# Moving the low parts, the experts' sums and the layer norms of an attention plus mixture-of-experts layer to other engines

**Trace summary.** How to read it: one execution, slowest core, us unless ns; L and a number is a source line. 1 busy time by engine, 2 the same in 40 slices (tenths; PEclk the granted TensorE clock), 3 DMA queues, 4 the chain that set the end, 5 groups by cost and what they waited for, 6 DMA issues and landing times. The chain is left out here.

```text
span 795.5 us, 17270 instructions
## 1 busy us (share of the span) xinstructions
PE 714.6 (90%) x5390; PEld 477.9 (60%) x5390; DVE 626.3 (79%) x1557; ACT 526.3 (66%) x952; POOL 504.0 (63%) x761
## 2 busy tenths in 40 slices
PE   5438699999999999999999999999998879699893
PEld 3226466666666666666666666666635657488672
DVE  4844688888888888898889987888895855777786
ACT  5521377777777777777776778767676546557662
POOL 8556656775677567766676787765062658446674
PEclk9859899999999999999999999999999979789997
DMA  6568788877877787778767888767604300033000
GB/s 188 129 199 262 230 243 247 244 225 225 258 225 221 222 261 228 219 225 258 218 201 215 230 248 228 220 197 229 177 1 139 136 1 0 5 107 103 14 14 27
DMA packets 172088, 139.67 MB, mean 176 GB/s; under 512 B 13360, under 2 KB 158448, under 8 KB 172000
## 3 DMA queue, kind: packets, MB, share of 16 engines
q1 hardware_dynamic: 170336, 135.61, 57.5%
q0 software_dynamic: 1088, 2.83, 1.3%
q10 hardware_dynamic: 576, 0.13, 0.1%
HBM read 97.38 MB, written 40.89 MB: 174 GB/s over the span
## 5 line engine op out<-in xcount | busy, mean ns | idle before, releaser
L996 ACT ACTIVATE probs<-tps 128x512 f32<-128x512 f32 x512 | 278.5, 597 | 117.9 <-PE tps L869 97.5
L1097 DVE TENSOR_REDUCE st<-nat 128x1 f32<-128x640 f32 (+1 forms) x256 | 218.3, 853 | 0.0
L1093 DVE CUSTOM_DVE_ANT_0 near<-nat,skew 128x384 f32<-128x384 f32 (+1 forms) x256 | 133.2, 520 | 79.9 <-PE nat L834 51.4
L786 POOL TENSOR_SCALAR fix<-cmask,raw 128x128 f32<-128x128 f32 x248 | 89.0, 380 | 153.3 <-ACT raw L1018 153.3
L821 PE MATMUL nat<-kst,qst 126*128 126x192 bf16 (+7 forms) x1056 | 155.4, 270 | 9.4 <-DMA pskew<-skew_ring 5.6
L790 POOL TENSOR_TENSOR raw<-raw,fix 128x1024 f32<-128x1024 f32 x62 | 146.9, 2370 | 5.2
L862 PE MATMUL tps<-qst,kst 128*128 128x512 bf16 (+3 forms) x512 | 141.8, 306 | 1.8 <-ACT probs L996 1.0
L906 PE MATMUL pv<-probs,vst 128*32 128x512 f32 x1024 | 136.4, 605 | 0.8 <-ACT probs L996 0.8
L1349 POOL TENSOR_TENSOR h_lo<-hf,h_hi 128x512 fp32r<-128x512 f32 x63 | 87.4, 1402 | 67.4 <-ACT hf L1543 67.4
L869 PE MATMUL tps<-ident,near 128*128 128x128 f32 x704 | 129.9, 274 | 0.0
L821 PEld LDWEIGHTS nat<-kst,qst 126*128 126x128 bf16 x1056 | 79.4, 97 | 60.7 <-DVE st L1093 29.6
(11 more groups left out here) (236 smaller groups left out, 1116.0 us busy)
## 6 DMA issues: line engine op xcount, KB each, us to landing
skew_ring<-raw SPq DMA_DIRECT2D x64, 512.0 KB, 4.0
skew<-skew_ring SPq DMA_DIRECT2D x32, 1024.0 KB, 6.1
pskew<-skew_ring SPq DMA_DIRECT2D x64, 512.0 KB, 6.0
probs<-gates_by_expert SPq DMA_DIRECT2D x4, 1536.0 KB, 9.1
kst<-kparts SPq DMA_DIRECT2D x32, 96.0 KB
skew_ring<-zeros SPq DMA_DIRECT2D x1, 2048.0 KB
kst<-kparts SPq DMA_DIRECT2D x32, 64.0 KB
raw<-in_L_ffn_W SPq DMA_DIRECT2D x2, 1024.0 KB, 10.8
```

The costliest lines, as they stand in the source:

```text
L786: last = nc.gpsimd.tensor_scalar(fix[:, t, :], mask[:], r[:, kind, t, col:col + 1], 0.0, ALU.mult, ALU.add)
L996: nc.scalar.activation(probs[:, n, :], tps[n % 2][:], ACT.Exp, scale=SCALE).then_inc(exp_done, 1)
L1093: nc.vector.tensor_tensor_reduce(out=near[u % 2][:, t, x0:x1], in0=nat[t % 2][:, 0:hi - lo], in1=skew[u % 2][:, t, x0:x1], scale=1.0, scal ...
L1097: nc.vector.reduce_max(st[:, t, 1:2], nat[t % 2][:, hi - lo:T], AX_X).then_inc(far_done, 1)
```

**Timings so far.**

| | us |
|---|---|
| median of 3 runs | 798.12 |
| the profiled execution | 797.62 |
| its span in the trace | 795.5 |
| TensorE busy, whole span | 714.6 (90%) |
| VectorE busy, whole span | 626.3 (79%) |
| ScalarE busy, whole span | 526.3 (66%) |
| GpSimd busy, whole span | 504.0 (63%) |

**Computes.**

```python
x = L0_attn_x                                   # (2, 1024, 128), 16 heads of 8
x = _layernorm(x + attention(x, ...))           # scores + c2p + p2c, softmax, Wo
gating = softmax(x @ Wg + bg)                   # 8 experts
top_k_indices = argsort(gating)[..., -2:]
h1 = einsum('bsd,edh->bseh', x, W1) + b1        # hidden 256
h3 = einsum('bsd,edh->bseh', x, W3) + b3
h = silu(h1 * h3)
expert_outputs = einsum('bseh,eho->bseo', h, W2) + b2
mixed = sum of the top two expert_outputs, weighted by gating
x = _layernorm(x + mixed @ Wf + bf)
```

**Patch.** VectorE now makes h_lo, four units behind hg. GpSimd adds the experts' outputs to the sum; VectorE copies the bias product out of PSUM first, since it is added like an expert's output. The inverse root of the second sequence's first norm is taken with ScalarE's square root and a reciprocal on VectorE, and ScalarE applies this norm. The closing norm of groups 0 and 1 is moved behind the last unit and to ScalarE, group 2 stays on GpSimd. A down projection comes six units after its first half instead of five. The computation of the gates is cut into eight parts, and begins at unit 20 instead of 24. wf, bf and b2 are loaded during attention, where GpSimd also adds bf for the first sequence.

```diff
+        GATE_AT = {(H + 12, 6): (0,), (H + 14, 4): (1,), (UNITS, 4): (2, 3), (UNITS, 5): (4, 5), (UNITS, 7): (6, 7)}
+        GATE_EXP, BIAS_AT = (H + 13, 2), H + 14
...
+                if s == BIAS_AT:
+                    pool.wait_ge(p_done, len(PROJ_AT))
+                    pool.wait_ge(keep["bf_in"], 16)
+                    nc.gpsimd.tensor_tensor(x, x, keep["bf"][:].unsqueeze(1).to_broadcast([P, NT, D]), ALU.add)\
+                        .then_inc(keep["x1_bf0"], 1)
...
-        DOWN_LAG = 5
+        DOWN_LAG = 6
...
-        ROOT_AT = 9
-        TOKENS_AT = {17: 2, 21: 3}
-        NORM_M, LOW_M, BIAS_M = 8, {14: 2, 18: 3}, {7: 0, 19: 1}
-        GATES_AT = 23
-        GATE_PARTS = {24: 0, 26: 1, 27: 2, 28: 3, 29: 4}
+        ROOT_AT, NORM_AT = 9, 11
+        TOKENS_AT = {14: 2, 17: 3}
+        LOW_K, BIAS_K = {4: 2, 6: 3}, 8
+        GATES_AT = 19
+        GATE_PARTS = {20: 0, 22: 1, 23: 2, 24: 3, 25: 4, 26: 5, 27: 6, 28: 7}
...
 GpSimd
+            for k in range(len(entries) - 1):
+                accumulate(k)        # nc.gpsimd.tensor_tensor(acc, gated[k % 2], acc, ALU.add)
+                if k in LOW_K:
...
+                if BIAS_K <= k < BIAS_K + NT:
+                    i = NT + k - BIAS_K
+                    nc.gpsimd.tensor_tensor(x1[:, i, :], x1[:, i, :], bf[:], ALU.add).then_inc(x1_bf, 1)
+            pool.wait_ge(rr2, 1)
             for i in range(NT, NT + 4):
-                normalised(y[:, i, :], y[:, i, :], i, od_first)
+                nc.gpsimd.tensor_scalar(y[:, i, :], y[:, i, :], mv[:, i, 0:1], rstd[:, i:i + 1],
+                                        ALU.subtract, ALU.mult).then_inc(od_pool, 1)
...
 TensorE, ahead of down projection k
-                    pe.wait_ge(*freed(k - 2))
+                    pe.wait_ge(mixed, k - 1)
...
 ScalarE
+                if n == ROOT_AT:
+                    act.wait_ge(rs, 2)
+                    nc.scalar.activation(rstd[:, NT:NTOK], mv[:, NT:NTOK, 1], ACT.Sqrt, bias=epsc[:]).then_inc(rt, 1)
+                if n == NORM_AT:
+                    act.wait_ge(rr, 1)
+                if NORM_AT <= n < NORM_AT + 4:
+                    for i in range(NT + 2 * (n - NORM_AT), NT + 2 * (n - NORM_AT) + 2):
+                        nc.scalar.activation(x1[:, i, :], y[:, i, :], ACT.Identity, bias=nmr[:, i:i + 1],
+                                             scale=rstd[:, i:i + 1]).then_inc(x1_done, 1)
...
 VectorE
+            def low(n):
+                wait_high(v, n)
+                v.wait_ge(hfd, pair + 1)
+                nc.vector.tensor_tensor(h_lo[:, pair % PAIRS, c, :], hf[pair % 2][:, c, :], h_hi[:, pair % PAIRS, c, :],
+                                        ALU.subtract).then_inc(lod, 1)
...
+                if n >= 4:
+                    low(n - 4)
                 if k < len(entries) and entries[k][2] + 1 == n:
                     weigh(k)
                     k += 1
-                if added_up < len(entries) and entries[added_up][2] + 2 == n:
-                    accumulate(added_up)
-                    added_up += 1
...
-                if ROOT_AT <= n < ROOT_AT + 4:
-                    v.wait_ge(rs, 2)
-                    inverse_root(nc, step, nw, mv[:, NT:NTOK, 1], rstd[:, NT:NTOK], rr, n - ROOT_AT)
+                if n == ROOT_AT + 1:
+                    v.wait_ge(rt, 1)
+                    inverses(slice(NT, NTOK), rr)
```

More of the change, by code:

```diff
@@ L188, in _ @@
             pool.dma_start(keep["bg"][:], a["L0_ffn_bg"].partition_broadcast(P)).then_inc(keep["w_gate"], 16)
+            pool.dma_start(keep["bf"][:], a["L0_ffn_bf"].partition_broadcast(P)).then_inc(keep["bf_in"], 16)
             head_mask(nc, pool, hmask, masks, 1)
@@ L472, in gate_part @@
     if part == 2:
-        nc.vector.tensor_tensor(t["beats"][:], other, mine, ALU.is_gt)
+        step(nc.vector.tensor_tensor(t["beats"][:], other, mine, ALU.is_gt))
+    if part == 3:
         step(nc.vector.tensor_tensor(t["ties"][:], other, mine, ALU.is_equal))
-    if part == 3:
+    if part == 4:
         lat = t["later"][:].rearrange("p e f -> p (e f)").unsqueeze(1).to_broadcast([P, NT, NE * NE])
         step(nc.vector.tensor_tensor(fl(t["ties"]), fl(t["ties"]), lat, ALU.mult))
+    if part == 5:
         step(nc.vector.tensor_tensor(fl(t["beats"]), fl(t["beats"]), fl(t["ties"]), ALU.add))
-    if part == 4:
+    if part == 6:
+        step(nc.vector.tensor_reduce(t["rank"][:], t["beats"][:], AX_X, ALU.add))
+    if part == 7:
         rank = t["rank"][:]
-        step(nc.vector.tensor_reduce(rank, t["beats"][:], AX_X, ALU.add))
         step(nc.vector.tensor_scalar(rank, rank, 1.5, None, ALU.is_lt))
@@ L609, in attention @@
         b0_step, later_set, g0_logit, g0_exp = (sem(n) for n in ("b0_step", "later_set", "g0_logit", "g0_exp"))
-        GATE_AT = {(H + 12, 6): 0, (H + 14, 4): 1, (UNITS, 4): 2, (UNITS, 5): 3, (UNITS, 7): 4}
-        GATE_EXP = (H + 13, 2)
+        GATE_AT = {(H + 12, 6): (0,), (H + 14, 4): (1,), (UNITS, 4): (2, 3), (UNITS, 5): (4, 5), (UNITS, 7): (6, 7)}
+        GATE_EXP, BIAS_AT = (H + 13, 2), H + 14
         def p_before(s, kinds):
@@ L704, in _ @@
                 sp.dma_start(keep["b1"][:], a["L0_ffn_b1"].rearrange("e (c p) -> p e c", p=P)).then_inc(keep["b_up"], 16)
+            for e in range(NE):
+                sp.dma_start(keep["b2rep"][e * NT:(e + 1) * NT, :], a["L0_ffn_b2"][e].partition_broadcast(NT))\
+                    .then_inc(keep["b2_in"], 16)
+            sp.dma_start(keep["wf"][:], a["L0_ffn_Wf"]).then_inc(keep["wf_in"], 16)
         @block.gpsimd
@@ L760, in _ @@
                         .then_inc(keep["lo0_done"], 1)
+                if s == BIAS_AT:
+                    pool.wait_ge(p_done, len(PROJ_AT))
+                    pool.wait_ge(keep["bf_in"], 16)
+                    x = keep["xb"][:, 0:NT, :]
+                    nc.gpsimd.tensor_tensor(x, x, keep["bf"][:].unsqueeze(1).to_broadcast([P, NT, D]), ALU.add)\
+                        .then_inc(keep["x1_bf0"], 1)
                 if not unit(u):
@@ L1114, in _ @@
                         inverse_root(nc, b0_wait, nw, mv[:, 0:NT, 1], rstd[:, 0:NT], b0_inv, t // 2)
-                    if (s, t) in GATE_AT:
-                        part = GATE_AT[s, t]
+                    for part in GATE_AT.get((s, t), ()):
                         if part == 0:
@@ L1192, in ffn @@
         b1, b3, wg, bg = (keep[n] for n in ("b1", "b3", "wg", "bg"))
-        wf = sb("wf", [P, D])
-        bf = sb("bf", [P, D])
-        b2rep = sb("b2rep", [NT * NE, D])
+        wf, bf, b2rep = keep["wf"], keep["bf"], keep["b2rep"]
+        nmr = sb("nmr", [P, NTOK])
         tile_mask = sb("tile_mask", [NT * NE, NT])
@@ L1213, in ffn @@
         weight = keep["probs"]
-        nw = sb("nw2", [P, 3, NT])
         warm = sb("warm", [P, 1])
@@ L1222, in ffn @@
         w2_hi_done, w2_lo_done = sem("w2_hi_done"), sem("w2_lo_done")
-        b2_in, wf_in, tm = sem("b2_in"), sem("wf_in"), sem("tm")
+        b2_in, wf_in, tm = keep["b2_in"], keep["wf_in"], sem("tm")
         ctxT, ctxT_c, proj, yadd = sem("ctxT"), sem("ctxT_c"), sem("proj"), sem("yadd")
-        dv, rs, rr, x1_done, x1_bf = (sem(n) for n in ("dv", "rs", "rr", "x1_done", "x1_bf"))
+        dv, rs, rt, rr, x1_done, x1_bf = (sem(n) for n in ("dv", "rs", "rt", "rr", "x1_done", "x1_bf"))
         st_done, x_lo_rest = sem("st_done"), sem("x_lo_rest")
@@ L1231, in ffn @@
         up, h3c, hgd, hfd = (sem(n) for n in ("up", "h3c", "hgd", "hfd"))
-        hid, lod, last_hi, last_f, lo_last = (sem(n) for n in ("hid", "lod", "last_hi", "last_f", "lo_last"))
+        hid, lod, last_hi, last_f = (sem(n) for n in ("hid", "lod", "last_hi", "last_f"))
         down, mixed, added = sem("down"), sem("mixed"), sem("added")
         fin, fy, rs2, rt2, rr2 = (sem(n) for n in ("fin", "fy", "rs2", "rt2", "rr2"))
-        od_first, od_last, stored = sem("od_first"), sem("od_last"), sem("stored")
+        od_act, od_pool, od_last, stored = (sem(n) for n in ("od_act", "od_pool", "od_last", "stored"))
         block = ctx.enter_context(nc.Block())
@@ L1245, in ffn @@
             for e in (0, 1, 2, 3, 4, NE, 5, 6, 7):
-                entries.append((g, e, PER_GROUP * g + (14 if e == NE else 2 * e + DOWN_LAG)))
+                entries.append((g, e, PER_GROUP * g + (15 if e == NE else 2 * e + DOWN_LAG)))
         ENTRY = {(g, e): k for k, (g, e, _) in enumerate(entries)}
[L1249 to L1255, removed]
         def adds(k):
@@ L1279, in ffn @@
         STATS_AT, MEANS_AT = {5: 2, 7: 3}, {6: 2, 8: 3}
-        ROOT_AT = 9
-        TOKENS_AT = {17: 2, 21: 3}
-        NORM_M, LOW_M, BIAS_M = 8, {14: 2, 18: 3}, {7: 0, 19: 1}
-        GATES_AT = 23
-        GATE_PARTS = {24: 0, 26: 1, 27: 2, 28: 3, 29: 4}
+        ROOT_AT, NORM_AT = 9, 11
[3 more added lines that the diff above has]
+        GATE_PARTS = {20: 0, 22: 1, 23: 2, 24: 3, 25: 4, 26: 5, 27: 6, 28: 7}
         FINAL_AT = {32: 0, 40: 1, 55: 2}
```

(114 more changed lines are left out.)

**After the run.** The edit saved 2.6% of the run time.

The kernel after takes 776.56 us (median of 4 runs, 774.56 to 779.86) against 797.74 us before: a ratio of 0.974, with a 95% interval of 0.9696 to 0.9784, or 21.2 us less. The profiled execution took 775.46 us, with a span of 773.7 us.

What follows compares the result with a forecast made beforehand. TensorE's matmuls bound the experts' stage, with jams between VectorE and GpSimd on top. Of 25 us of waits and lowered clock, 5 us for gates, 1 or 2 for the root and 1 to 2 for jitter stay lost; about 17 gained: 781 us (771 to 791).

Steps and rivals of the forecast that it cites:

- TensorE sets the pace and jams are the loss: Experts' stage: 18 matmuls bound a pair of units at 4.2 us; the rest is lost in jams between VectorE and GpSimd.
- the reach of the change: Experts' stage: TensorE's waits of 16.7 us plus 8 us from its lowered clock, some 25 us that could be gained.
- The jams are between VectorE and GpSimd: Experts' stage: TensorE's waits for low parts (6.4 us), gates (6.2 us) and sums (4.1 us) all come from these two engines.
- the first jam: Experts' stage: TensorE's 6.4 us of waits for GpSimd's low parts, put down to jams between VectorE and GpSimd.
- The price of the low part: Each unit on VectorE: a low part was taken to cost 0.85 us there, against 1.40 us on GpSimd.
- the fear that it would take 1.4 us on every unit: Rival: VectorE's low parts and GpSimd's sums slow each other, 803 us; chance of slower by over 0.5%: 0.04.
- A pair: Two units on VectorE: 2 x 0.75 + 2 x 0.85 + 0.68 = 3.9 us, under TensorE's 4.2 us.
- The allowance for the gates: Around units 20 to 28: gates of some 7 us come on top, and 5 us of waits stay.
- What ScalarE's square root costs: Square root on ScalarE with two table loads of 1.3 us: a loss of 1 or 2 us.
- The closing chain: Kernel's end, behind the last down projection: stays the same.

**Why the prediction was right in its time and wrong in its cause.**

**The main cause.** The gain of 21.2 us comes from the side work, not from the exchange of low parts and sums. With all side work moved and the exchange undone the kernel took 774.2 us, against 776.6 us with both and 789.8 us with the exchange alone (before: 797.6 to 799.1 us). Three pieces make it up, two of them tried by themselves. The inverse root of the second sequence's norm left VectorE: alone it brought 788.5 us, with units 9 to 16 of the experts' stage down from 27.8 to 18.1 us. The computation of the gates ends one unit earlier, in unit 28: putting only their old schedule back took the kernel after from 776.6 to 786.1 us, of which the traces show 7.5 us in units 16 to 32 and the rest ahead of the edit. And units 32 to 60, in which closing norms' roots stood on VectorE, take 63.1 to 63.7 us in all kernels that moved them behind the loop, and 66.7 to 66.8 us in all that did not, with the exchange or without it. This third piece was never moved alone, so that the roots are its cause is argued and not shown.

**TensorE sets the pace and jams are the loss: right in the main.** The prediction took the waits and the lowered clock, some 25 us, as the reach of the change, and left 17 us as gain: 781 us, with a range of 771 to 791 that holds the measured 776.6 us. Part of this is luck. The two jams gave 9.8 us (units 9 to 16) and 9.2 us (units 16 to 32). Outside them, where the prediction had counted no gain, units 32 to 63 gave 5.9 us (units 32 to 60 went from 2.38 to 2.25 us each); and the end of the kernel, said to stay the same, gave 3.8 us back. Two readings were off and did no harm: the stage from 604 us to the end lasts 191 us before and not 172, which is the way from the first to the last hg (173.3 us), and GpSimd got 31 sums and not 35.

**The jams are between VectorE and GpSimd: this step failed for the second.** The prediction put all its losses down to jams between these two engines, and moving the low parts off GpSimd was the first thing it credited. The wait for the gates was no such jam: with the low parts off GpSimd and the gates' old schedule, TensorE still waited 6.9 and 7.6 us in two kernels (6.2 us before). TensorE ran nearly two units ahead of VectorE, so whatever VectorE had to do in units 28 and 29 ahead of the gates was idle time for TensorE. With only the small last part moved from unit 28 to 29, the wait rose from 1.3 to 4.0 us (1.1 us of it because that part's last operation took 1.34 us beside a sum on GpSimd); with the parts lumped as before but ending in unit 25, there was no such wait and the same total time (776.7 us).

**For the first jam it was right, but one remedy was enough.** Either frees it: the exchange alone brought units 9 to 16 to 19.1 us, the root's move alone to 18.1 us, both to 18.0 us. Two remedies for one jam do not add up, which is why the exchange was worth 9 us alone (789.8 against 799.1 us) and no gain shows on top. In the timeline of the kernel before, the first integer operation of the root on VectorE stretches over five operations of GpSimd (four rows, the first of two); the two timelines:

```profile
627.30 5.53 DVE L447 TENSOR_SCALAR nw<-nw 128x8 int32<-128x8 int32 x1
632.86 0.17 DVE L448 TENSOR_SCALAR nw<-nw 128x8 int32<-128x8 int32 x1
```

```profile
627.22 0.72 POOL L1367 TENSOR_SCALAR b2diag<-b2rep,tile_mask 64x128 f32<-64x128 f32 x2
627.91 1.29 POOL L1349 TENSOR_TENSOR h_lo<-hf,h_hi 128x512 fp32r<-128x512 f32 x1
629.17 2.40 POOL L1354 TENSOR_TENSOR xb<-xb,bf 128x1024 f32<-128x1024 f32 x1
631.54 1.25 POOL L1349 TENSOR_TENSOR h_lo<-hf,h_hi 128x512 fp32r<-128x512 f32 x1
```

GpSimd's row of work ends at 631.54 + 1.25 = 632.79 us, VectorE's operation at 627.30 + 5.53 = 632.83 us. The root was spread over four units, so its result came only at 638.65 us. On GpSimd the first norm that needs it stood ahead of the next low part, and TensorE needed this low part:

```profile
638.76 0.79 POOL L1357 TENSOR_SCALAR xb<-raw,mv,rstd 128x128 f32<-128x128 f32 x1 [5.96 <-DVE rstd L455]
639.51 1.62 POOL L1349 TENSOR_TENSOR h_lo<-hf,h_hi 128x512 fp32r<-128x512 f32 x1
...
641.19 0.80 PE L1435 MATMUL pf<-h_lo,w_hi 128*128 128x512 f32 x1 [4.50 <-POOL h_lo L1349]
```

GpSimd stood still for 5.96 us with the low part in its queue, and TensorE, which had waited 2.4 us for the hg behind the long integer operation, now waited 4.5 us, with the clock at 0.63 and 0.51 in the two stretches from 638 to 650 us. That is why two so different moves free the same jam: one brings the root's result early, the other takes the low part out of the queue behind it. With the exchange and the root still on VectorE, this operation took 1.30 us and the next 2.33 us, 2.1 us less together; GpSimd still waited 2.2 us for the root, but with no low part behind it, and TensorE's longest wait for a low part was 1.5 us. The Trainium skill, "GPSIMD Engine Reference", Specifications, says that GpSimd shares its SBUF interfaces with VectorE, with contention when VectorE runs an instruction in a 2-port mode or with two SBUF inputs. The trace agrees for the second kind: the low part on VectorE, which reads two SBUF tiles, takes 0.68 us alone and 1.34 us beside one GpSimd sum (716.0 us in the kernel after), while hg, with one input in PSUM, stays between 0.71 and 0.76 us over all 64.

**The price of the low part was right.** 0.85 us was taken for one on VectorE, 0.88 us measured; the fear that it would take 1.4 us on every unit did not come true. A pair costs VectorE what the prediction said, and TensorE hardly waits for the low parts (3.1 us in all).

**The allowance for the gates was too large.** 5 us of waits were left for them; 1.3 us came. Beginning them earlier has its price in units 16 to 24 instead: 22.6 us, against 19.5 us in the same kernel with the gates' old schedule, with the clock at 1.00. What ScalarE's square root costs (1 to 2 us were taken) no two kernels tell apart.

**The closing chain is not the same.** The prediction gave it no change. From the last unit's hg to the end it takes 20.3 us after and 16.5 us before; with the exchange undone it takes 17.4 us, and with the exchange alone 18.9 us. So the exchange takes 2.4 to 2.9 us of the 3.8, and the closing norms that now stand behind the loop are left for the rest. VectorE's low parts there are stretched beside GpSimd's sums, as the timeline of the kernel after shows for each engine:

```profile
758.75 3.09 DVE L1634 TENSOR_TENSOR h_lo<-hf,h_hi 128x512 fp32r<-128x512 f32 x2
```

```profile
758.31 2.98 POOL L1349 TENSOR_TENSOR raw<-gated,raw 128x512 f32<-128x512 f32 x2 [1.23 <-DVE gated L1644]
```

Two low parts take 3.09 us where they would take 1.4 us alone. How the exchange's share splits between this and the later down projections was not tried.

**The clock makes a wait dearer.** Behind the gates' wait of 7.6 us, in the kernel with their old schedule, TensorE ran about 6 us at 0.52, half of 2.4 GHz, with matmuls starting 0.43 us apart instead of 0.23, some 3 us lost on top of the wait. Behind the wait of 4.0 us it read 0.82 in the next stretch of 6 us; behind 1.3 us it stayed at 1.00. The Trainium skill, "TensorE: Matmul & The Clock Gate", section "HAM oscillation — how this bites in real kernels", describes the same for a kernel whose TensorE waits for transfers: an idle stretch is followed by one in which it starts cold, at half its rate, and the cost is paid again at each such stretch. The trace agrees, with 0.52 behind the wait of 7.6 us.

**What to carry to other kernels.**

Where an engine that runs ahead has to fetch a small result from one that runs behind, count the units between them: the wait is all that lies in the late engine's queue up to the result, here 6 to 8 us for an operation of 0.3 us. One unit was worth 4.2 us here, and cutting the same work finer nothing that shows. Look also for what stands in a queue behind an operation that waits: a low part behind a norm that waited for a root stopped TensorE for 4.5 us. Find out which single move opens a jam before paying for a second one; here the exchange of the two big operations brought nothing on top (and cost 2.4 to 2.9 us at the kernel's end), and moving side work of a few us made all of the gain. An equal sum of busy times says nothing of either.

**What the runs showed of the hardware that was not expected.**

A 128x8 integer operation on VectorE lasted 5.53 us, through five GpSimd operations in a row that began before or during it, and ended with the last of them; the next one of that shape, with GpSimd idle, took 0.17 us. It did not get in between them. That it works on integers is not what matters: the operation ahead of it in the same trace, on 128x8 floats, took 1.27 us (626.00 to 627.27), through a low part on GpSimd that ended at 627.24 us. In the kernel with the exchange alone the same two operations on VectorE ended at 628.27 and 630.63 us, where GpSimd's operations ended at 628.24 and 630.60 us:

```profile
626.97 1.30 DVE L447 TENSOR_SCALAR nw<-nw 128x8 int32<-128x8 int32 x1
628.30 2.33 DVE L448 TENSOR_SCALAR nw<-nw 128x8 int32<-128x8 int32 x1
```

```profile
626.94 1.30 POOL L1341 TENSOR_TENSOR raw<-gated,raw 128x512 f32<-128x512 f32 x1 [3.55 <-DVE gated L1640]
628.19 2.41 POOL L1345 TENSOR_TENSOR xb<-xb,bf 128x1024 f32<-128x1024 f32 x1
```

Why it got in between two GpSimd operations here (at 628.27 us, when the next had been running 0.08 us) and not before stays open.
